# The ring in SBUF for the descriptors of GpSimd's gathers: 32 KB per partition in place of 16 KB

## The chip, the cores and the metric

The kernel runs on one core of one Trainium2 chip. The metric is the time of one execution on the device, in microseconds (us). A time that is given for a kernel is the median of several runs; a profile is one further execution, and it has a time of its own.

## What is computed

Two graph layers over 8 graphs of 2048 nodes with 256 channels. The first takes, for each node, its first 25 neighbours by the adjacency matrix, gathers their rows, takes the maximum over them, and multiplies. The second is an attention over all neighbours.

```python
def _L0_gnn_ref(A, X, W, b):                    # S = 25
    scores = jnp.where(A != 0, -jnp.arange(N), neg_inf)
    vals, idx = jax.lax.top_k(scores, S)
    feats = jax.vmap(lambda x, i: x[i])(X, idx)  # the gather
    agg = jnp.where(valid, feats, neg_inf).max(axis=2)
    agg = jnp.where((degree <= S)[..., None], jnp.maximum(agg, 0.0), agg)
    return jax.nn.relu(jnp.concatenate([X, agg], -1) @ W + b)
...
h = jnp.maximum(_layernorm(x), 0.0); x = x + _L0_gnn_ref(adj, h, ...)
h = jnp.maximum(_layernorm(x), 0.0); x = x + _L1_gnn_ref(h, adj, ...)
```

`_L1_gnn_ref` computes `wh = h @ W`, scores `leaky_relu(s1 + s2)` masked by the adjacency matrix, a softmax over 2048 columns, and the product with `wh`.

## The kernel before

The nodes of all graphs are 128 tiles of 128 nodes, and one tile enters per step. Stages of different tiles lie beside each other in a step: at step k, VectorE (DVE) finds the 25 picks of tile k, GpSimd (POOL) gathers the rows of tile k, VectorE takes the maximum for tile k-2 ("u"), and the attention runs for tile k-18 with its multiplication for tile k-19 and its result for tile k-20. `run_steps` runs the same list of steps on each engine, in loops where steps are alike; the order within a step is written out by hand for each engine, and semaphores join them. There is no scheduler. The last steps, from 130 on, have no gather and only finish the attention.

The gathers are the part that the change touches. GpSimd issues 25 indirect DMAs per tile, 3200 in all, each at line 399. One of them reads 128 rows of 256 float32 (1 KB each) from a table in HBM, `first_table` for the first graph (400 gathers) and `table` for the others (2800), and writes them to one of 25 places of `rows[:, slot]` in SBUF. `rows` has two slots, taken in turn. Ahead of the 25 gathers of tile k, GpSimd waits for `agg_made` to reach k-1, that is until VectorE is done with the rows of tile k-2, whose slot is the same, and for `picks_made` to reach k+1, the picks of tile k, which VectorE writes at line 670:

```python
                    wait(pool, agg_made, k - 1)
                    hold(pool, picks_made, k + 1)
                    for i in range(PICKS):
                        pool.indirect_dma_start(
                            out=rows[:, slot, i * CH:(i + 1) * CH], out_offset=None,
                            in_=first_table if "f" in stages else table,
                            in_offset=bass.IndirectOffsetOnAxis(ap=picks[:, slot, i:i + 1], axis=0),
                        ).then_inc(rows_loaded[slot], 16)
```

All other DMAs are issued by SyncE (SP) and ScalarE (ACT) and use no such ring: 1 MB of the adjacency matrix twice per step (`adj_pick`, `adj_att`), and the rows of x, h, x1 and the result, 128 KB each. VectorE's maximum over a tile's gathered rows begins at line 497 (two operations) and goes on at line 500 (22), with the last two at lines 505 and 507; the last of these makes `agg_made`.

## Time and profile before

| | us |
|---|---|
| median of 3 runs | 4288.41 |
| lowest and highest of them | 4282.93 and 4295.33 |
| the profiled execution, its own time | 4288.28 |
| its span in the profile | 4286.5 |
| busy in the span: VectorE / GpSimd / TensorE / ScalarE | 3030.7 / 3044.0 / 2708.0 / 1881.8 |

The profiled execution spends 1.8 us outside its span. Busy time of GpSimd is the time in which it writes descriptors for a gather; the moving of the rows themselves is done by the DMA engines and counted there. "issue" as the releaser of an idle time means that the engine waited for nothing that the profile shows.

### The profile page before, as it was taken

The page shows a single profiled execution, that of the slowest core. Times are in us where ns is not written, and L with a number is a line of the kernel's source. Part 1 is how long each engine was busy: PE and PEld are TensorE (multiplying, and loading weights), DVE is VectorE, ACT ScalarE, POOL GpSimd, SP SyncE. Part 2 cuts the span into 40 slices and gives each one's busy share as a digit, 9 for nine tenths or more (in the row PEclk, how much of TensorE's full clock was granted, in tenths as well). Part 3 has the DMA queues.
Part 4 walks back from the last instruction along what each step waited for, and adds up shares of the span by engine and source line. Part 5 has one row for each costly group of instructions (what it writes and reads, how often), then busy time and mean ns, then how long its engine had stood idle before and what let it go on. Part 6 is the DMA issues. An engine that isn't in the chain of part 4 may idle for free. (4 is left out here: it accounts for less than half of the span.)

```text
span 4286.5 us, 57981 instructions
## 1 busy us (share of the span) xinstructions
PE 2708.0 (63%) x14106; PEld 2010.2 (47%) x14212; DVE 3030.7 (71%) x9943; ACT 1881.8 (44%) x2416; POOL 3044.0 (71%) x3232
## 2 busy tenths in 40 slices
PE   2333356676666666666666676666666766766679
PEld 1222234554544545445445454454454554545467
DVE  6666677777776777767677767777777777777755
ACT  3221234444444445444444444444444444544345
POOL 6777777777777777777777777777777777777700
PEclk9655568787887878878788778887887787878789
DMA  7455656677566776667666675667756676666633
GB/s 243 154 167 153 163 196 206 200 191 202 197 199 195 203 190 212 199 198 200 187 212 190 204 199 186 209 197 203 192 194 206 199 194 184 200 195 193 167 94 105
DMA packets 320567, 811.70 MB, mean 189 GB/s; under 512 B 69475, under 2 KB 184934, under 8 KB 287462
## 3 DMA queue, kind: packets, MB, share of 16 engines
q0 software_dynamic: 153600, 419.64, 37.2%
q1 hardware_dynamic: 114182, 343.20, 22.4%
q10 hardware_dynamic: 52704, 48.00, 3.3%
q8 instruction: 25, 0.41, 0.0%
q14 instruction: 56, 0.46, 0.0%
HBM read 756.02 MB, written 54.53 MB: 189 GB/s over the span
## 5 line engine op out<-in xcount | busy, mean ns | idle before, releaser
L399 POOL DMA_INDIRECT rows<-table,picks x2800 | 2656.0, 949 | 887.5 <-issue 838.7
L868 PE MATMUL att_ps<-wh,prob_t 128*128 128x257 f32 (+1 forms) x4096 | 997.2, 387 | 0.0
L500 DVE TENSOR_TENSOR update_ps<-update_ps,rows 128x256 f32<-128x256 f32 x2816 | 967.5, 426 | 0.0
L868 PEld LDWEIGHTS att_ps<-wh,prob_t 128*128 128x128 f32 x4096 | 755.4, 194 | 90.7
L928 PE MATMUL update_ps<-ident,h 128*128 128x128 f32 x256 | 88.1, 448 | 719.3 <-ACT h L796 719.3
L497 DVE SCALAR_TENSOR_TENSOR update_ps<-update_ps,rows 128x256 f32<-128x256 f32 x256 | 97.8, 428 | 558.4 <-DMA rows<-table,picks 487.2
L399 POOL DMA_INDIRECT rows<-first_table,picks x400 | 379.9, 950 | 143.0 <-issue 140.3
L860 PE MATMUL pt_ps<-ident,e 128*128 128x128 f32 x2048 | 375.3, 314 | 75.7 <-ACT e L755 57.8
L790 ACT ACTIVATE ha_t<-update_ps 128x512 f32<-128x512 f32 x128 | 76.4, 597 | 742.2 <-PE update_ps L920 738.4
L928 PEld LDWEIGHTS update_ps<-ident,h 128*128 128x128 f32 x256 | 37.0, 204 | 778.0 <-ACT h L796 778.0
L762 ACT ACTIVATE prob_t<-pt_ps 128x512 f32<-128x512 f32 x512 | 303.6, 593 | 205.9 <-PE pt_ps L860 205.7
L835 PE MATMUL nbr_ps<-ident_b,nbr_sign 128*128 128x128 bf16 x2048 | 185.6, 244 | 324.0 <-ACT nbr_sign L714 299.1
L924 PE MATMUL update_ps<-w_sb,ha_t 128*128 128x256 f32 x1024 | 332.5, 481 | 87.9 <-ACT ha_t L790 87.9
L860 PEld LDWEIGHTS pt_ps<-ident,e 128*128 128x128 f32 x2048 | 299.8, 167 | 153.7 <-issue 59.9
L796 ACT ACTIVATE h<-x,ln_shift,ln_scale 128x256 f32<-128x256 f32 x128 | 76.7, 599 | 647.2 <-DVE ln_shift L641 647.2
L835 PEld LDWEIGHTS nbr_ps<-ident_b,nbr_sign 128*128 128x128 bf16 x2048 | 145.3, 109 | 384.9 <-issue 233.0
L721 ACT ACTIVATE is_nbr_t<-nbr_ps 128x1024 bf16<-128x1024 bf16 x256 | 262.2, 1024 | 119.9 <-PE nbr_ps L835 118.1
L924 PEld LDWEIGHTS update_ps<-w_sb,ha_t 128*128 128x128 f32 x1024 | 230.6, 236 | 160.5 <-ACT ha_t L790 123.7
L932 PE MATMUL update_ps<-w1s,h_t 128*128 128x257 f32 x512 | 266.2, 675 | 60.6 <-ACT h_t L801 60.6
L741 ACT ACTIVATE e<-z_ps,s 128x2048 f32<-128x2048 f32 x112 | 220.4, 1967 | 180.0 <-PE z_ps L885 180.0
L542 DVE CUSTOM_DVE_ANT_0 e<-z_ps,e 128x2048 f32<-128x2048 f32 x112 | 256.6, 2291 | 51.7 <-ACT e L741 48.4
L755 ACT ACTIVATE e<-e,neg_max 128x2048 f32<-128x2048 f32 x128 | 256.2, 2002 | 4.1
(94 smaller groups left out, 4133.6 us busy)
## 6 DMA issues: line engine op xcount, KB each, us to landing
adj_pick<-adj SPq DMA_DIRECT2D x128, 1024.0 KB
adj_att<-adj SPq DMA_DIRECT2D x128, 1024.0 KB
rows<-table,picks POOLq DMA_INDIRECT x2800
x_upd<-x SPq DMA_DIRECT2D x128, 128.0 KB, 5.3
x_rows<-x ACTq DMA_DIRECT2D x128, 128.0 KB
x_att<-x_rows SPq DMA_DIRECT2D x128, 128.0 KB, 5.1
out<-result ACTq DMA_DIRECT2D x128, 128.0 KB
h_upd<-table SPq DMA_DIRECT2D x112, 128.0 KB, 5.4
```

The costliest lines, as they stand in the source:

```text
L399: pool.indirect_dma_start(out=rows[:, slot, i * CH:(i + 1) * CH], out_offset=None, in_=first_table if "f" in stages else table, in_offset= ...
L500: written[i % 2] = done(dve.tensor_tensor(half, half, place, ALU.max))
L542: dve.tensor_tensor_reduce(out=e[:, slot, :], in0=scores, in1=lifted, scale=1.0, scalar=-3.0e38, op0=ALU.add, op1=ALU.max, accum_out=row_m ...
L721: act.activation(is_nbr_t[:, 8 * half:8 * half + 8, :], nbr_ps[:], ACT.Square).then_inc(nbr_t_made, 1)
L741: act.activation(lifted, scores, ACT.Relu, bias=s1[:, bass.ds(att % (2 * TILES_PER_GRAPH), 1)], scale=(1 - LEAKY_SLOPE) / LEAKY_SLOPE).the ...
L755: act.activation(e[:, slot, :], e[:, slot, :], ACT.Exp, bias=neg_max[:, slot:slot + 1]).then_inc(prob_made, 1)
L762: act.activation(prob_t[:, q, :, :], pt_ps[:], ACT.Copy).then_inc(pt_made, 1)
L835: last = pe.transpose(nbr_ps[:, j, :], nbr_sign[:, col:col + P], ident_b[:])
L860: last = pe.transpose(pt_ps[:, j, :], e[:, 1 - slot, col:col + P], ident[:])
L868: last = pe.matmul(att_ps[:, 0:CH + 1], prob_t[:, q, j, :], wh[:, bass.ds(place, 1), :], start=node_tile == 0, stop=node_tile == TILES_PER ...
L924: pe.matmul(y_ps, ha_t[:, j, :], w0_sb[:, j, :], start=j == 0, stop=False)
L932: pe.matmul(wh_ps, h2_t[:, j, :], w1s[:, j, :], start=j == 0, stop=j == 1)
```

## The change

The object that builds the program gets the size of the ring as an argument: 32768 bytes per partition in place of the 16384 that it has without one. No line of the kernel's engine programs is changed, and each engine has the same instructions in the same order in both kernels. The tensors in SBUF begin 16 KB further on in each partition.

```diff
-    nc = bacc.Bacc("TRN2", target_bir_lowering=False, num_devices=1)
+    nc = bacc.Bacc("TRN2", target_bir_lowering=False, num_devices=1, dynamic_dma_scratch_size=32768)
```

## Rows read from the trace of the kernel before

**Rows 1.** The page: span, busy time by engine, and the slices of GpSimd and DMA.
```profile
span 4286.5 us, 57981 instructions
PE 2708.0 (63%) x14106; PEld 2010.2 (47%) x14212; DVE 3030.7 (71%) x9943; ACT 1881.8 (44%) x2416; POOL 3044.0 (71%) x3232
...
POOL 6777777777777777777777777777777777777700
```

**Rows 2.** Groups of instructions, GpSimd: count, busy us, mean ns, idle before, its releasers.
```profile
L399 POOL DMA_INDIRECT rows<-table,picks x2800 | 2656.0, 949 | 887.5 <-issue 838.7 <-DVE picks L670 46.3 <-DVE agg L507 2.4
L399 POOL DMA_INDIRECT rows<-first_table,picks x400 | 379.9, 950 | 143.0 <-issue 140.3 <-DVE picks L670 2.4 <-DMA table<-h_out 0.3
```

**Rows 3.** Waits of GpSimd: us in total, times, longest us.
```profile
POOL rows L399 <- issue: 979.0, 3144, 21.5
POOL rows L399 <- DVE picks L670: 48.7, 47, 4.8
POOL rows L399 <- DVE agg L507: 2.4, 8, 0.3
```

**Rows 4.** GpSimd in order of time, four places: start us, us, instruction, idle before.
```profile
31.55 1.12 POOL L399 DMA_INDIRECT rows<-first_table,picks  x1 [21.50 <-issue]
32.98 0.94 POOL L399 DMA_INDIRECT rows<-first_table,picks  x1 [0.31 <-issue]
...
174.35 0.95 POOL L399 DMA_INDIRECT rows<-first_table,picks  x1 [0.30 <-issue]
...
3210.30 1.04 POOL L399 DMA_INDIRECT rows<-table,picks  x1 [0.30 <-issue]
...
4075.52 0.95 POOL L399 DMA_INDIRECT rows<-table,picks  x1 [0.30 <-issue]
```

**Rows 5.** Line 399, forms: duration ns min/median/max, first and last start.
```profile
L399 POOL DMA_INDIRECT rows<-table,picks x2800: 940/946/1414, 533.3 to 4075.5; - x187
L399 POOL DMA_INDIRECT rows<-first_table,picks x400: 942/946/1146, 31.6 to 532.0; - x134
```

**Rows 6.** Line 399 in stretches of 140 us: busy, count, clock, DMA share, GB/s.
```profile
31.00:171.00 140.00, 105.64 (x112) 0.84 0.62 207
171.00:311.00 140.00, 105.96 (x112) 0.59 0.50 155
1300.00:1440.00 140.00, 105.95 (x112) 0.83 0.67 192
2700.00:2840.00 140.00, 105.86 (x113) 0.81 0.63 204
3320.00:3460.00 140.00, 105.88 (x113) 0.72 0.66 199
3830.00:3970.00 140.00, 105.89 (x113) 0.83 0.61 191
```

**Rows 7.** The page, DMA queues: q0 is GpSimd's; packets, MB, share of 16 engines.
```profile
q0 software_dynamic: 153600, 419.64, 37.2%
q1 hardware_dynamic: 114182, 343.20, 22.4%
```

**Rows 8.** GpSimd's DMA queue in the stretch 3830 to 3970 us alone.
```profile
q0 software_dynamic: 5424, 14.82, 37.6%
...
rows<-table,picks POOLq DMA_INDIRECT x113
```

**Rows 9.** VectorE in order of time: its first operation after the last gather.
```profile
4080.94 0.76 DVE L497 SCALAR_TENSOR_TENSOR update_ps<-update_ps,rows 128x256 f32<-128x256 f32 x2 [6.41 <-DMA rows<-table,picks]
```

**Rows 10.** Waits of VectorE: the three longest in total.
```profile
DVE update_ps L497 <- DMA rows<-table,picks: 487.2, 92, 10.4
DVE x L618 <- PE update_ps L925: 250.4, 101, 5.6
DVE s_rest L569 <- ACT s_parts L815: 141.0, 118, 5.1
```

**Rows 11.** The last stretch: busy (count) of PE, PEld, DVE, ACT, POOL; clock, DMA.
```profile
4077.00:4286.50 209.50, 174.94 (x883) 143.34 (x882) 118.33 (x146) 112.10 (x129) 0.00 (x0) 0.94 0.30 100
```

## The prediction

> **What bounds the kernel now.** I read the busy times first. No engine is above 71%, so they alone name no bound [rows 1]; but GpSimd's slices are level at 7 from the second one to the end of the gathers and fall to 0 after them, which looks like an engine that does one thing at one pace. The groups of GpSimd's instructions say which: 2800 + 400 gathers of line 399, with a mean of 949 and 950 ns, and an idle time ahead of them that nearly all has "issue" as releaser, so no engine and no transfer that the profile shows [rows 2]. In order of time the pattern is: a gather of 0.94 or 0.95 us, 0.30 us of nothing, the next gather [rows 4]. One gather therefore costs 1.25 us, from one start to the next, and 25 of them, one tile, cost 31.25 us.
>
> The gathers' stretch can be added up. It begins at 31.55 us [rows 4]. Busy time is 2656.0 + 379.9 = 3035.9 us [rows 2]. The idle time on "issue" is 979.0 us, of which 21.5 lie ahead of the first gather, which leaves 957.5 us over 3143 gaps, 0.305 us each; waits for picks add 48.7, for the maximum 2.4, and for a store of a table 0.3 [rows 2, 3]. 31.55 + 3035.9 + 957.5 + 48.7 + 2.4 + 0.3 = 4076.4, and the last gather starts at 4075.52 and takes 0.95, so ends at 4076.5 [rows 4]. The rest of the span, 4286.5 - 4076.5 = 210.0 us, has no gather at all [rows 11]. So the kernel is GpSimd's rate of issuing gathers for 4045 us, 94% of the span, and a tail of attention for 210. VectorE is the one that waits: its largest wait, 487.2 us in 92 pieces, is for the gathered rows at line 497 [rows 10]. What VectorE gives back late is small, since GpSimd waited only 47 times for picks, 48.7 us with the usual gap of 0.30 in each, so 48.7 - 47 x 0.30 = 34.6 us net [rows 3].
>
> **What the change could touch.** Three things: how often a new gather finds the ring full, what one gather costs to write, and where the tensors lie.
>
> **The full ring.** GpSimd can be held by a full ring only if enough gathers are outstanding. The code puts a ceiling on that: ahead of tile k it waits until the rows of tile k-2 have been used, so at most two tiles, 50 gathers, are ever on their way. The trace shows far fewer. The last gather ends at 4076.5, and VectorE starts on its tile's rows at 4080.94 [rows 4, 9]: 4.4 us, the time of 4.4 / 1.25 = 3.5 further gathers. In the middle of the kernel the queue keeps up: 153600 packets over 3200 gathers are 48 for each [rows 7], and in a stretch in which 113 gathers were issued the DMA engines worked off 5424 packets, 5424 / 48 = 113 [rows 8]. Nothing piles up.
>
> How many gathers fill 16 KB no row says, but rows say whether it ever mattered. A ring that fills does so once at the start, and from then on gathers would be slower than before. Compare the stretches of 140 us [rows 6]: the first 112 gathers take 105.64 us of busy time, the next 112 take 105.96, and later stretches 105.86 to 105.95 for 112 or 113. The count per stretch doesn't fall, and the mean is 0.943 us in the first and 0.937 to 0.946 after. The gap is 0.31 us after the first gather and 0.30 us at 174 us and at 3210 us [rows 4]. A wait for ring space would stand in the gap or in the duration, and neither has one. So the term is 0 us: nothing is held, and twice the room frees nothing.
>
> **The price of one gather.** The change adds no work to it that I can name: the same 128 rows, the same 48 packets. The trace has no run at another ring size, so I bound the term from both sides. Downwards: some gathers are longer than the rest, up to 1414 ns against a median of 946 [rows 5]. If all of that were the ring's, and all of it went, the gain would be 3035.9 - 3200 x 0.946 = 8.7 us, 0.2% of the time. Upwards: the nearest row is the same excess grown; if the larger area made it three times as large, it would cost 2 x 8.7 = 17.4 us. I take 0, since the first pass over a fresh ring is no faster than the later ones [rows 6] and the long gathers stand in the middle of regular ones, with the same gap of 0.30 ahead of them (the one of 1.04 at 3210.30) [rows 4].
>
> **The shift of the tensors by 16 KB.** 186,620 bytes of tensors and 32,768 of ring are 219,388 bytes per partition. Instructions and shapes are the same, so for every operation the durations of the trace stand; VectorE, ScalarE and TensorE have idle time in which a few ns would vanish (VectorE 487.2 us ahead of line 497 alone [rows 10]). What hides it is GpSimd's pace; without that cover, in the tail, the busiest engine, TensorE, has 174.9 us [rows 11], and even 1% of that is 1.7 us. 0 us.
>
> **Sum.** 31.55 to the first gather + 4044.9 of gathers + 210.0 of tail = 4286.5, unchanged, plus the 1.8 us outside the span: 4288.3 us, the profiled execution's own time. The median of the runs is 0.1 us from that, so no correction is due.
>
> **The rivals.** First, faster: **the ring does hold GpSimd**, but evenly, so that the 0.30 us of gap contains a piece of housekeeping on the ring that is paid at every gather and shrinks with more room. For it: the gap is GpSimd's largest idle time, 957.5 us, and the profile names no cause. Against it: the gap is 0.31 and 0.30 in the first gathers, when nothing can yet be old enough to be cleared away. If a tenth of each gap went, it would be 3143 x 0.03 = 94 us. But VectorE has to deliver its picks faster too: GpSimd already waits for them in 47 tiles, and I take half as lost there, so 47 us net, 4241 us. It decides from 12.9 / 3200 = 4 ns per gather.
>
> Second, slower: **the descriptors' writes get in the way more often.** The ring and the tensors above it are moved, and GpSimd writes into the ring at the time when VectorE and ScalarE read and write SBUF. Place: the gathers above 1000 ns of line 399. Price: the excess of 8.7 us three times as large, +17.4 us, 4306 us. All of it would reach the end, since GpSimd has no slack. For it: such gathers exist, up to 1414 ns [rows 5]. Against it: in the first stretch and later, with the writes at ever other places of the ring, the busy time per gather is the same to 1% [rows 6]. It decides from the same 4 ns per gather, that is when the excess, 2.7 ns per gather now, becomes about 2.5 times as large. The Trainium skill has a rule for such hold-ups: "SBUF — State Buffer", in "SBUF: two separate sides", says that GpSimd can't write descriptors while VectorE is in a two-port mode. By it the long gathers would depend on what VectorE does and not on the ring's size, and the time would stay.
>
> Third, **the change doesn't do what it says**: the ring in use keeps its size and only the tensors move. Nothing in the profile could tell this from my forecast, and it gives the same 4288.
>
> **How the numbers follow.** The measurement of this kernel tells about 0.3%, 12.9 us, from no change. No change, my forecast with the third rival in it: 0.91. The gain of 8.7 us also lies in it. Faster, the first rival: 0.04. Slower, the second rival: 0.05. The predicted time is the likeliest case's, 4288 us. The range starts from the runs shown, 4282.9 to 4295.3, and takes in the bound downwards, 4288.3 - 8.7 = 4279.6; upwards it reaches the edge of what counts as the same, 4301, which takes in most of the upper bound's way to 4306. Its low end is 4278, a little below the bound, since single runs lay 5 us below the median. The first rival at 4241 and the second at 4306 stay outside, 0.09 together.
>
> **What would show each step right or wrong.** In the profile after, line 399 should have the median 946 ns and the gap 0.30; 140 us should hold 112 or 113 gathers; GpSimd's wait on "issue" should be near 979 us and that for picks between some 30 and 70; the last gather should start near 4075.5 and the tail last 210 us. A gap below 0.30, or a busy sum of line 399 below 3027 us, would say that the ring did cost something. A median above 946, or a maximum and a mean that rose with the median unchanged, would be the second rival. What would make the forecast wrong beside these is a price of the larger ring that is paid outside the span, where the profile of before has 1.8 us.

## The result, and the profile after

| | before | changed |
|---|---|---|
| median, us | 4291.63 (4282.93 to 4295.33, 4 runs) | 4331.54 (4327.86 to 4345.41, 4 runs) |
| the profiled execution, us | 4288.28 | 4334.82 |
| ratio to before, 95% interval | | 1.0102 (1.0073 to 1.0131) |

The kernel is 1.0% slower. No change was forecast, and the measured time lies outside the range of 4278 to 4301.

The waits of GpSimd in the changed kernel (us in total, times, longest us) answer to [rows 3]:

```profile
POOL rows L399 <- issue: 1033.7, 3143, 21.6
POOL rows L399 <- DVE picks L670: 42.8, 53, 5.4
POOL rows L399 <- DVE agg L507: 1.2, 4, 0.3
```

Its groups of instructions, with the mean ns of one, answer to [rows 2]:

```profile
L399 POOL DMA_INDIRECT rows<-table,picks x2800 | 2655.6, 948 | 930.7 <-issue 889.1 <-DVE picks L670 40.7 <-DVE agg L507 0.9
L399 POOL DMA_INDIRECT rows<-first_table,picks x400 | 379.9, 950 | 147.0 <-issue 144.6 <-DVE picks L670 2.1 <-DVE agg L507 0.3
```

Writing one gather's descriptors costs what it did: 2655.6 + 379.9 = 3035.5 us against 3035.9. The loss is in the idle time on "issue", 1033.7 - 979.0 = +54.7 us. Less waiting for picks (-5.9), for the maximum (-1.2) and for the store (-0.3), a busy time 0.4 lower and a tail 0.3 shorter give -8.1 in all, and 54.7 - 8.1 = 46.6, which is the difference of the two profiled executions, 46.5.

The idle time is not spread out. In order of time the usual gap is still 0.30 us, but at a few places GpSimd stands still for up to 7.3 us. One of them, with VectorE and SyncE beside it (start us, us, instruction, idle before):

```profile
2580.90 0.95 POOL L399 DMA_INDIRECT rows<-table,picks  x1 [0.30 <-issue]
...
2582.15 0.94 POOL L399 DMA_INDIRECT rows<-table,picks  x1 [0.30 <-issue]
...
2583.06 0.34 SPq L324 DMA_DIRECT2D adj_pick<-adj  x1
...
2588.49 0.76 DVE L497 SCALAR_TENSOR_TENSOR update_ps<-update_ps,rows 128x256 f32<-128x256 f32 x2 [6.86 <-DMA rows<-table,picks]
...
2590.41 0.94 POOL L399 DMA_INDIRECT rows<-table,picks  x1 [7.32 <-issue]
2591.66 0.95 POOL L399 DMA_INDIRECT rows<-table,picks  x1 [0.30 <-issue]
```

Their places are regular. Line 399 in stretches that end just ahead of a stall (busy, count of gathers, clock, DMA share, GB/s):

```profile
31.00:350.40 319.40, 240.12 (x253) 0.66 0.56 180
350.40:509.40 159.00, 118.82 (x125) 0.55 0.59 152
509.40:825.00 315.60, 237.79 (x250) 0.74 0.63 200
825.00:988.50 163.50, 118.70 (x125) 0.79 0.70 192
```

253 gathers, then 125, then 2 x 125, then 125: every stall comes after 128 + a multiple of 125, which is always ahead of the fourth gather of a tile (128 = 5 x 25 + 3); the only other gap on "issue" above 0.34 us is one of 0.41 us. Of the 25 such places in the 3200 gathers, 19 have a gap above 0.34 us, and these are 54.9 us beyond the usual 0.30. The kernel before has no gap on "issue" above 0.34 us after its first gather. And the stalls end with the same event: VectorE begins line 497, for which it waits for the rows of the tile before, and GpSimd goes on 1.92 us later (2590.41 - 2588.49). In 17 of the 19 stalls VectorE was itself waiting for these rows, and the distance is 1.92 or 1.93 us in all of them; in the other two VectorE had other work and began late, and the distance is shorter, 1.73 and 1.80. So GpSimd waits there for the last gather of the tile before to land, a gather that it issued only four gathers ago.

### The profile page after: what moved, and what is told of

It is laid out like the page before. It is cut to its first block and busy times, and to the rows that moved or that the text cites. A ratio compares the mean times of both kernels' runs of the same rounds, so it can differ in the third digit from the quotient of the medians.

```text
span 4333.0 us, 58087 instructions
## 1 busy us (share of the span) xinstructions
PE 2735.5 (63%) x14212; PEld 2017.3 (47%) x14212; DVE 3030.9 (70%) x9943; ACT 1881.0 (43%) x2416; POOL 3043.6 (70%) x3232
## 5 line engine op out<-in xcount | busy, mean ns | idle before, releaser
L399 POOL DMA_INDIRECT rows<-table,picks x2800 | 2655.6, 948 | 930.7 <-issue 889.1
L399 POOL DMA_INDIRECT rows<-first_table,picks x400 | 379.9, 950 | 147.0 <-issue 144.6
L924 PE MATMUL update_ps<-w_sb,ha_t 128*128 128x256 f32 x1024 | 349.8, 501 | 87.9 <-ACT ha_t L790 87.9
L924 PEld LDWEIGHTS update_ps<-w_sb,ha_t 128*128 128x128 f32 x1024 | 242.8, 249 | 165.6 <-ACT ha_t L790 124.4
```

Source lines behind the costliest of these rows:

```text
L399: pool.indirect_dma_start(out=rows[:, slot, i * CH:(i + 1) * CH], out_offset=None, in_=first_table if "f" in stages else table, in_offset= ...
L924: pe.matmul(y_ps, ha_t[:, j, :], w0_sb[:, j, :], start=j == 0, stop=False)
```

## The experiments

**Theory A, the bookkeeping.** GpSimd keeps a list of its gathers and strikes none off as they land; it strikes them off in bulk when the list or the ring is full. The list holds 128, whatever the ring. For the bulk it must see a gather landed, the last of the tile before. With 16 KB the ring is full first, after 113 gathers by the estimate of the prediction, which is the fourteenth gather of a tile (113 = 4 x 25 + 13): there the last gather of the tile before is 14 back (it was issued 14 gathers before the one that would wait) and has long landed. With 32 KB the list is full first, at the fourth gather of a tile, and that gather is 4 back. **Rival B, the place:** the shifted tensors or the moved descriptors cost time. **Rival C, the size:** the loss comes with each pass over the ring or grows with its size.

**The place alone.** The ring stays at 16 KB, and an unused tensor moves all others.

```diff
+        sb("pad", [P, 4096])
         ident = sb("ident", [P, P])
```

> The ring stays at 16 KB; an unused tensor of 16 KB per partition is put ahead of all others, so that every tensor lies where it lies in the changed kernel. Theory A (bookkeeping: in the changed kernel GpSimd stands still ahead of gathers 129, 254, 379 and every 125th further one, always the fourth of a tile, until the last gather of the tile before has landed, because there it clears its list of gathers; the list's length in the 16 KB kernel puts that at another place of a tile): time of the kernel before, 4290 us within 0.3%, wait of GpSimd on issue 979 us, no gap above 0.4 us on issue. Rival B (the place of the tensors or of the descriptors costs time): time of the changed kernel, some 4330 us, with the gaps of up to 7 us at the fourth gather.

Measured: 4295.08 us, ratio 1.000 (0.9991 to 1.0010). GpSimd's waits:

```profile
POOL rows L400 <- issue: 979.7, 3144, 21.6
POOL rows L400 <- DVE picks L671: 59.8, 46, 4.8
```

The issue wait is that of before, within 0.7 us, and no gap at a fourth gather is above 0.34 us; three of 0.46 us ahead of a tile's first gather are a little above the 0.4 that was expected. Rival B is out for the tensors' place.

**A quarter more room than before.**

```diff
+    nc = bacc.Bacc("TRN2", target_bir_lowering=False, num_devices=1, dynamic_dma_scratch_size=20480)
```

> The ring has 20 KB (20480 bytes), a quarter more than before. Theory A: the list of gathers is full at 128 entries, whatever the room beyond them, so everything is as with 32 KB: stalls at gathers 129, 254, 379, sum of wait on issue near 1034 us, time 4330 us within 0.4%. Rival C (the stall comes with each pass over the ring, or grows with its size): a quarter more room gives a quarter of the loss of 40 us, 4300 us, and other gather numbers at which it stalls. Rival B: a shift of 4 KB in place of 16, anything between.

Measured: 4347.85 us, ratio 1.0124 (1.0107 to 1.0141). All of the loss is there with a quarter of the extra room (52 us here, beside runs of the kernel before of 4295.76, and so just above the 4330 within 0.4% that was expected). Line 399 in stretches that end just ahead of the first three stalls:

```profile
31.00:193.90 162.90, 121.32 (x128) 0.79 0.61 202
193.90:352.00 158.10, 118.38 (x125) 0.56 0.51 152
352.00:511.00 159.00, 118.80 (x125) 0.58 0.58 151
```

The places are again 128, 253 and 378 gathers, as with 32 KB. The first was one of the six without a visible stall in the changed kernel's profile; here it has 2.59 us. The number doesn't follow the ring's size, so it is a limit of its own, and rival C is out. The wait on "issue" is 1031.4 us here, 52.4 more than before.

**The same place in every tile.**

```diff
+    nc = bacc.Bacc("TRN2", target_bir_lowering=False, num_devices=1, dynamic_dma_scratch_size=4096)
```

> The ring has 4 KB. By an estimate from the Trainium skill, page DMA: Bandwidth & Descriptors (a descriptor has 16 bytes, 9 of them per gather and DMA engine), it holds 28 gathers. Theory A: full at the fourth gather of every tile but the first, 127 times, each with a wait for the last gather of the tile before, as in the changed kernel, which does so 25 times for 54.9 us above the usual gap, 2.2 us each. 127 x 2.2 = 279 us more than before, less what waits for picks give back: about 4290 + 265 = 4555 us. Rival C, in the sense that a smaller ring is the better one: no slower than before, 4290 us. A plain full ring that waits for its oldest gather alone: the oldest of 28 has long landed, so 4290 us too.

Measured: 4436.31 us, ratio 1.0330 (1.0313 to 1.0347). Slower by 140 us, with gaps above 0.34 us at the fourth gather of 76 of the 127 tiles and none at another place within a tile, but half of what was expected. Its waits and one of its stalls:

```profile
POOL rows L399 <- issue: 1151.7, 3151, 21.6
POOL rows L399 <- DVE picks L670: 14.6, 48, 0.3
```

```profile
2129.58 0.94 POOL L399 DMA_INDIRECT rows<-table,picks  x1 [0.30 <-issue]
2135.45 0.77 DVE L497 SCALAR_TENSOR_TENSOR update_ps<-update_ps,rows 128x256 f32<-128x256 f32 x2 [9.38 <-DMA rows<-table,picks]
2136.22 0.95 POOL L399 DMA_INDIRECT rows<-table,picks  x1 [5.70 <-issue]
```

Two things make the difference. The wait on "issue" rose by 1151.7 - 979.0 = 172.7 us and that for picks fell by 34.1: a GpSimd that is late anyway doesn't wait for VectorE, and 172.7 - 34.1 = 138.6. And each stall is shorter: it goes on 0.77 us after line 497 begins (2136.22 - 2135.45), in 75 stalls 0.76 or 0.77, where the changed kernel takes 1.92. This second difference is taken up again below.

**The semaphore, not the size.** The ring has 32 KB; the last 9 gathers of a tile count on a semaphore of their own. VectorE waits for both at the same place.

```diff
+HEAD = 16
-                        ).then_inc(rows_loaded[slot], 16)
+                        ).then_inc((rows_loaded if i < HEAD else tail_loaded)[slot], 16)
...
-                    dve.wait_ge(rows_loaded[slot], in_slot(upd, slot) * (PICKS * 16))
+                    dve.wait_ge(rows_loaded[slot], in_slot(upd, slot) * (HEAD * 16))
+                    dve.wait_ge(tail_loaded[slot], in_slot(upd, slot) * ((PICKS - HEAD) * 16))
```

> The ring has 32 KB as in the changed kernel, but the last 9 gathers of a tile count on a semaphore of their own; VectorE waits for both semaphores at the place where it waited for one. Theory A in its finer form (the clearing waits for the oldest among the last gathers of each semaphore): at the fourth gather of a tile that is now the last gather of the tile two before, 29 gathers back, which has long landed. No stall, wait on issue near 979 us, 4290 us, the time of the kernel before. If the clearing waits for the last gather of the previous tile whatever its semaphore, or if the cause is the place or the size (rivals B, C): 4330 us with the gaps still there.

Measured: 4294.12 us, ratio 0.9995 (0.9986 to 1.0005). The loss is gone, with the large ring. GpSimd's wait on issue:

```profile
POOL rows L400 <- issue: 973.9, 3124, 21.5
```

This bears out the finer form: GpSimd looks for the last gather of each semaphore in its list and waits for the oldest of these. The fourth gather of a tile no longer has the 4-back gather as that, but the last one two tiles back. The longest gap on "issue" within a tile is 0.43 us, at four gathers (1229, 1629, 2029, 2829), all of them 128 + a multiple of 100 gathers after the start, as it has to be where a bulk leaves 28 entries.

**384 bytes apart.**

```diff
+    nc = bacc.Bacc("TRN2", target_bir_lowering=False, num_devices=1, dynamic_dma_scratch_size=18048)
```

> The ring has 18048 bytes; by the same estimate it holds 125 gathers. Theory A: it is full ahead of the first gather of a tile (25 x 5), when no gather of this tile is in the list yet, so the oldest of the last gathers per semaphore is that of the tile two before, 26 gathers back, which has landed: no stall at all, wait on issue near 979 us, time of the kernel before, 4293 us within 0.3%. Rival C (more room costs): a little slower than before.

```diff
+    nc = bacc.Bacc("TRN2", target_bir_lowering=False, num_devices=1, dynamic_dma_scratch_size=18432)
```

> The ring has 18432 bytes, 384 more than the run beside it; by the estimate it holds 127 gathers. Theory A: full at the third gather of every fifth tile (gathers 128, 253, 378), one gather earlier than in the changed kernel, so each stall is longer by the 1.25 us of one gather: 54.9 + 25 x 1.25 = 86 us at most, 4290 + 75 = 4365 us, some 70 us slower than the ring of 18048 bytes. Rival C: no difference between 18048 and 18432 bytes.

Measured: 4289.74 us, ratio 1.0014 (1.0004 to 1.0024), with 18048 bytes; 4358.12 us, ratio 1.0168 (1.0144 to 1.0192), with 18432. 384 bytes cost 68.4 us. With 18432 all of the 25 places, now ahead of the third gather, have a gap, and together with two small ones at a tile's start they are 79.6 us above the usual. One of them:

```profile
986.51 0.94 POOL L399 DMA_INDIRECT rows<-table,picks  x1 [0.30 <-issue]
994.27 0.76 DVE L497 SCALAR_TENSOR_TENSOR update_ps<-update_ps,rows 128x256 f32<-128x256 f32 x2 [8.88 <-DMA rows<-table,picks]
996.20 0.94 POOL L399 DMA_INDIRECT rows<-table,picks  x1 [8.75 <-issue]
```

This is the sharpest test of the places, and theory A gave the size as well (75 us expected, 70.5 over its own runs of before). The run also settles whether GpSimd waits for VectorE itself: in two of the 25 stalls it goes on before VectorE begins line 497, once by 3.83 us, so it doesn't wait for VectorE, and what is left is the landing:

```profile
1639.80 0.95 POOL L399 DMA_INDIRECT rows<-table,picks  x1 [1.25 <-issue]
1643.63 0.76 DVE L497 SCALAR_TENSOR_TENSOR update_ps<-update_ps,rows 128x256 f32<-128x256 f32 x2
```

With 18048 bytes no gap lies within a tile, but one part of the expectation failed: the wait on "issue" was not 979 us.

```profile
POOL rows L399 <- issue: 1000.1, 3150, 20.9
POOL rows L399 <- DVE picks L670: 23.9, 45, 2.8
```

What is longer on "issue" is shorter on picks, 21.1 against 24.8 us. The places are where the bulk falls on a tile's first gather and the picks are late. There GpSimd starts 3.21 us or a little more after the picks are written, and not 0.77 us as elsewhere:

```profile
1065.61 0.95 POOL L399 DMA_INDIRECT rows<-table,picks  x1 [0.30 <-issue]
1069.56 0.24 DVE L670 TENSOR_SCALAR picks<-top_keys,table_base 128x25 uint32<-128x25 f32 x1 [0.20 <-DVE top_keys L667]
1073.01 0.95 POOL L399 DMA_INDIRECT rows<-table,picks  x1 [6.45 <-issue]
```

So a bulk also takes time of its own, 2.44 us here, which shows where GpSimd had nothing left to do and does not show in the kernel before, at the 31 places where the theory puts its bulks.

**Seven back.**

```diff
+    nc = bacc.Bacc("TRN2", target_bir_lowering=False, num_devices=1, dynamic_dma_scratch_size=8192)
```

> The ring has 8 KB; by the estimate it holds 56 gathers. Theory A: full at the seventh gather of every second tile (gathers 57, 107, 157), 63 times; there the last gather of the tile before has 3 x 1.25 = 3.75 us more to land than in the changed kernel, so only its longest stalls are left: of its 19, five were above 3.75 us, 13 us of them beyond it. 63 / 25 x 13 = 34 us at most, 4300 to 4325 us, gaps only at the seventh gather. A plain full ring that waits for its oldest gather: 4293 us.

Measured: 4288.76 us, ratio 1.000 (0.9989 to 1.0011), better than expected. 8 of the 63 places have a gap above 0.34 us, the longest of 3.58, all ahead of the seventh gather; a shorter wait for picks pays for them. One of them:

```profile
1547.18 0.95 POOL L399 DMA_INDIRECT rows<-table,picks  x1 [0.30 <-issue]
1550.15 0.76 DVE L497 SCALAR_TENSOR_TENSOR update_ps<-update_ps,rows 128x256 f32<-128x256 f32 x2 [8.98 <-DMA rows<-table,picks]
1551.20 0.94 POOL L399 DMA_INDIRECT rows<-table,picks  x1 [3.08 <-issue]
```

Here GpSimd goes on 1.05 us after line 497 begins. With the runs above that makes a series for the restart, the time from VectorE's start of line 497 to GpSimd's next gather. By the theory a bulk with 4 KB strikes off 25 gathers and the restart measured 0.77 us; with 8 KB it is 50 gathers and 1.05; with 18432 bytes, 20 KB and 32 KB it is 125 and 1.92 or 1.93. From 25 to 50 the rise is 0.28 us, 11 ns per gather, and from 50 to 125 it is 0.88 us, 12 ns per gather. The expectations for 4 KB and 8 KB had taken the stall of the changed kernel, with its 125, and so were too high.

**Why the last gather lands late.** Two kernels, with 32 KB and with 16 KB, in which the load for the picks is an eighth. The other columns stay those of the first tile, so both kernels gather other rows and return another output; they serve to measure only:

```diff
-                    sp.dma_start(adj_pick[:], tile_rows(adj_rows, k + 1)).then_inc(adj_pick_loaded, 16)
+                    sp.dma_start(adj_pick[:, 0:256], tile_rows(adj_rows, k + 1)[:, 0:256]).then_inc(adj_pick_loaded, 16)
```

> Ring of 32 KB, as in the changed kernel; of each tile's rows of the adjacency matrix for the picks only the first 256 of 2048 columns are loaded (the others stay those of tile 0, so the picks and the output are others). It tells why a tile's last gather lands late: in 15 of the 17 stalls looked at, this 1 MB load had been issued in the 9 us before. Theory: with 128 KB in its place the rows land some 2 us after their gather is issued, the stalls at the fourth gather nearly vanish (sum under 15 us in place of 54.9), and the time comes within 15 us of its partner at 16 KB. If the lag has another cause (the gathers among themselves): the stalls stay near 55 us and the two differ by 40 us.

> The partner of the run above with the ring of 16 KB and the same small load (same change of the output). GpSimd is still the bound at 1.25 us per gather, so 4250 to 4292 us, less by what waits for picks (34 us net) shrink; no gap on issue above 0.5 us.

Measured: 4266.53 us (ratio 0.9929, 0.9913 to 0.9946) with 32 KB and 4262.84 us (0.9924, 0.9907 to 0.9940) with 16 KB. The difference between the rings falls from 40 us to 3.7, and GpSimd's waits on issue are 4.4 us apart:

```profile
POOL rows L399 <- issue: 990.1, 3167, 21.6
```

```profile
POOL rows L399 <- issue: 985.7, 3164, 21.5
```

Seven of the 25 places still have a gap above 0.34 us, 1.56 at most, and these are 3.8 us beyond the usual in place of 54.9. So most of the stalls' length comes with the 1 MB load of the adjacency matrix, behind which the last rows land late; in the changed kernel it had been issued within the 9 us before GpSimd went on in 15 of the 17 stalls at whose end VectorE waited too. It is not the only cause: the last stall, 1.81 us ahead of gather 3129, has no such load in the 35 us before it. What the change of the gathered rows does beside the smaller load was not told apart. Both kernels are also faster than the one before: GpSimd's wait for picks falls from 48.7 us to 13.8 and 12.3.

**A version faster than both.** The two semaphores, and VectorE waits for the last 9 gathers only where it needs them:

```diff
-                    dve.wait_ge(rows_loaded[slot], in_slot(upd, slot) * (PICKS * 16))
+                    dve.wait_ge(rows_loaded[slot], in_slot(upd, slot) * (HEAD * 16))
...
+                    dve.wait_ge(tail_loaded[slot], in_slot(upd, slot) * ((PICKS - HEAD) * 16))
                     maximum(range(16, PICKS - 1))
```

> A version meant to be faster than both. Ring of 16 KB, the last 9 gathers of a tile on a semaphore of their own, and VectorE waits for these 9 only ahead of the maximum over them, not ahead of the first. VectorE starts earlier on a tile and delivers its picks earlier, so the 48.7 us in which GpSimd waits for picks should shrink, to as little as the usual gap of 0.30 each: 34 us at most, 4260 to 4285 us. If that wait has another cause than the late rows: 4293 us, no change. On the ring: the clearing is 39 gathers back, no stall.

> The version with two semaphores per tile and the late wait for the last 9 gathers (4250.9 us at 16 KB), with the ring of 32 KB. Theory A: the clearing at the fourth gather looks 29 gathers back, so the larger ring costs nothing here: the same time as at 16 KB, ratio to the kernel before 0.991 within 0.3%. If the ring of 32 KB costs in itself: 40 us more, ratio 1.001.

Measured: 4250.93 us with 16 KB, ratio 0.9916 (0.9901 to 0.9931), and 4250.68 us with 32 KB, ratio 0.9894 (0.9878 to 0.9911) over other runs of before. GpSimd's waits with 16 KB:

```profile
POOL rows L400 <- issue: 980.4, 3148, 21.7
POOL rows L400 <- DVE picks L672: 15.8, 52, 0.3
```

52 waits for picks with 0.30 us in each: the usual gap, and nothing more. The 34.6 us net that [rows 3] gave are all gone, and with a tail some 2 us shorter they are the gain of 37 us. That is more than was expected, 34 us at most and 4260 to 4285 us: the whole net wait went, and not a part of it. With the two semaphores no loss by the larger ring is left: the medians are 0.25 us apart, on two chips whose kernels before were at 4287.6 and 4295.85 us, and the ratios 0.9916 and 0.9894.

## Why the prediction was wrong

**What bounds the kernel** held. GpSimd's rate sets the time in both kernels, the stretch of gathers adds up in the same way, and its stalls reached the end one for one, less 8 us.

**The full ring** is the step that failed. The prediction put it as: "GpSimd can be held by a full ring only if enough gathers are outstanding", with the ceiling of 50. The runs show that being held has little to do with how many are outstanding. Landed gathers stay in the list until a bulk, so the list is full every 100 or 125 gathers in any case, and what counts is how far back the gather lies that the bulk waits for. The term was put at 0 us; the 19 stalls that it left out are 54.9 us. The comparison of the first 112 gathers with later ones was read as a sign that the ring never mattered, on the premise that "A ring that fills does so once at the start", after which every gather would be slower; the runs show a single wait every 25, 50, 100 or 125 gathers and the usual gap between. The comparison was right for the kernel before, where by the theory the bulk falls 14 gathers behind the one it waits for, but it said nothing of a ring of another size; the conclusion that "twice the room frees nothing" left out that it could move the place.

The estimate of 113 gathers in the ring came from the Trainium skill, "DMA: Bandwidth & Descriptors", sections "Terms" and "SWDGE vs HWDGE vs iDMA", which has a descriptor as 16 bytes and each direction's ring over 16 partitions. That each of these partitions serves one DMA engine, and that a gather takes 9 descriptors there, was worked out from it. The places of the stalls bear this out: the estimate gives 28, 56 and 125 gathers for 4096, 8192 and 18048 bytes, and the runs had the places there. For 18432 bytes the plain division gives exactly 128 (18432 / 16 / 9), and the place was after 127, so at least one descriptor of the ring stays unused; with one taken off, the other three numbers and the 113 stay as they are. The ring of 16 KB itself leaves no trace of its place.

The number that would have priced the stall stood in the prediction: the last gather of the last tile ended 4.4 us before its rows were used [rows 4, 9]. To the fourth gather of the next tile it is 0.30 + 3 x 1.25 = 4.05 us, and the restart takes 1.92 of them, so any lag above some 2.1 us is a stall. The restart could not be read from the trace of before, but the lag could; it was used only to count how many gathers are outstanding.

**The price of one gather** held: its median is 946 ns and its usual gap 0.30 us in both, and the busy time is 0.4 us lower. The upper bound of 17.4 us was no bound for the change, since it looked at durations and not at the waits ahead of them.

**The shift of the tensors** held at 0 us, shown alone with the 16 KB ring and the unused tensor.

**The rivals.** The faster one did not happen: the gap did not shrink, and the larger room gave nothing back. The slower one had the sign and a wrong mechanism: the long gathers are no more of a burden, and 4306 us fell short of 4332. That the ring stays as it was is out, since GpSimd stalls at other gathers for each size. None of the rivals asked at which gather the bookkeeping falls.

## What to carry to other kernels

Where GpSimd issues DMAs back to back, look in its order of time for single long gaps on "issue" and count the DMAs between them; a fixed count (here 125) points to bookkeeping, and its price is the lag of the DMA that it waits for. Which DMA that is depends on the semaphores: a second semaphore per tile moved it from 4 back to 29 back and made the kernel indifferent to the ring's size. Such a semaphore also lets the consumer start on the first part, which here gave 0.8 to 1.1%.

## What had not been expected of the hardware

GpSimd's list of gathers holds 128 whether the ring has 20 or 32 KB. Each further gather that is struck off adds 11 to 12 ns to the restart, from 25 to 125 of them, and it shows only where GpSimd has run dry: at a bulk that falls on a late tile's start it stands in the open, 2.44 us. At 12 ns each, the 100 gathers that are struck off there are 1.2 us, so about as much again is not explained. Why a bulk is invisible in the kernel before was not tried and stays open, and so its bulks, at 113 + a multiple of 100 gathers, are inferred from the other sizes and not seen.
